# First feed-forward overlapped with the last pair of heads, its normalisations moved from VectorE to ScalarE and GpSimd

## The edit

The last pair is written out instead of going through `pair`. The tokens of the first batch are normalised and transposed inside it; the first two `gate_up` steps are issued among its scores; all silus come behind its last exponential. `down(0)` goes ahead of the last `project_out`, whose two halves now take a bank each. VectorE keeps the statistics and the products; ScalarE applies the norms as `rstd * x - mean * rstd` and multiplies the tokens with the core's mask; GpSimd computes root and shift and adds the normed result to x; VectorE sums the masked tokens in one reduction. GpSimd's wait for `late` is gone; ScalarE waits for it in batch 2.

```diff
 # TensorE
-            for g in range(ALL):
+            for g in range(ALL - 1):
                 pair(g)
...
+            g = ALL - 1
+            for kt in range(4):
+                for c in ((1, 0) if kt + 1 < 4 else (1,)):
+                    scores(g, kt + 1, c)
+                for c in range(CHUNKS):
+                    weigh(g, kt, c)
+                if kt == 0:
+                    sum_keys(g - 1)
+                if kt == TURN_X:
+                    transposed_x(B)
             pe.wait_ge(consts_done, 4)
...
+            gate_up(0, 0)
+            scores(g, 5, 1)
+            pe.wait_ge(exps, PER_PAIR * g + unit(3, 0) + 1)
+            gate_up(0, 1)
+            scores(g, 6, 1)
+            weigh(g, 4, 1)
+            weigh(g, 5, 1)
+            scores(g, 7, 1)
+            weigh(g, 6, 1)
+            weigh(g, 7, 1)
+            pe.wait_ge(ms_free, 1)
+            gate_up(0, 2)
+            pe.wait_ge(ms_free, 2)
+            gate_up(0, 3)
+            pe.wait_ge(exps, PER_PAIR * ALL)
+            gate_up(0, 4)
+            release[0] = release[1] = (ms_free, 3)
+            sum_keys(g)
+            pe.wait_ge(ms_free, 4)
+            gate_up(0, 5)
+            tokens(1)
+            down(0)
+            for half in range(2):
+                project_out(B - 1, half)
+            for b in range(1, B):
                 for k in range(2 * FT):
-                    if k == TOKENS_AT and b > 0:
+                    if k == TOKENS_AT:      # now 5, was 4
                         tokens(b + 1)
...
 # ScalarE
+            gate(0, 0)
+            gate(0, 1)
+            gate(0, 2)
+            gate(0, 3)
+            drain_av(g, 1)
+            gate(0, 4)
+            drain_sums(g)
+            gate(0, 5)
+            normalise_ffn_tokens(1)
+            drain_tokens(1)
+            normalise_ffn_tokens(2)
+            normalise_down(0)
+            for half in range(2):
+                normalise_last_out(half)
+            for b in range(1, B):
                 for k in range(2 * FT):
...
+                    gate(b, k)
+                    if k == 2 and b > 1:
+                        normalise_down(b - 1)
+                if b == 2:
+                    act.wait_ge(late_loaded, DMAS)
+                if b > 1:
+                    mask_own(b - 2)
+                normalise_ffn_tokens(b + 2)
...
 # GpSimd
-            pool.wait_ge(attended, 2 * B)
-            pool.wait_ge(late_loaded, DMAS)
...
+            def add_down(b):
+                roots_and_shifts(TILES)
+                pool.wait_ge(down_read, b + 1)
+                x = x_all[:, b * TILES:(b + 1) * TILES, :]
+                nc.gpsimd.tensor_tensor(x, x, y[:], ALU.add).then_inc(ffn_added, 1)
...
 # VectorE
             for b in range(1, B):
-
-                moments(TILES, tile, half_ready)
-                gated(b, 0)
-                less_mean()
-                gated(b, 1)
-                add_outputs(b - 1)
-                for k in range(2, 2 * FT):
+                if b > 1:
+                    down_statistics()
+                    dve.wait_ge(xn_ready, B + b + 2)
+                    negated_moments(TILES)
+                for k in range(2 * FT):
                     gated(b, k)
+                if b > 1:
+                    pick_own(b - 2)
...
                 if b == B - 1:
                     own_tokens(0)
-                tokens(b + 2)
+                ffn_statistics(b + 2)
+                if b < B - 1:
+                    dve.wait_ge(*((normed, 2 * B) if b == 1 else (down_read, b)))
+                negated_moments(TILES)
```

More of the change, by code:

```diff
@@ L80 @@
 SPARE = 3
-TOKENS_AT = 4
+TOKENS_AT = 5
 STEPS1 = GROUPS * TILES // 2
@@ L95 @@
 OWN_IN_STEP = {14: 1}
+MASK_IN_STEP, PICK_IN_STEP = {2: 2, 7: 3}, {4: 2, 9: 3}
 OWN_MOMENTS_AT, OUTPUTS1_AT = 12, 2
@@ L263, in block_program @@
         wide = [st[:, 0], st[:, 1], ms[:]]
+        wide_of = lambda b, k: wide[(2, 0, 2, 0, 1, 0)[k]] if b == 0 else wide[k % 3]
+        gates_of = lambda b, f: outT[:, (ALL + f) % SLOTS] if b == 0 else hT[:, f]
         half1 = [av[:, 0:CH], av[:, CH:T]]
@@ L462, in transposed_x @@
                 for half in range(2):
-                    to = take(half, by=(xT_ready, 2 * b + half + 1))
+                    to = take(half, by=(xT_ready, 2 * b + half + 1) if (b, half) != (B, 1) else (turned_done, 1))
                     for i in range(4):
@@ L591, in project_out @@
                 else:
-                    to = take(0)
+                    to = take(half, by=(normed, 2 * b + half + 1))
                 for p in range(PAIRS):
@@ L669, in tokens @@
                 pe.wait_ge(xn_ready, B + n + 1)
-                if n == 0:
+                pe.wait_ge(turned_done, n)
+                if n == 1:
                     pe.wait_ge(av_free, 2 * ALL)
                 else:
-                    pe.wait_ge(turned_done, n)
-                if n >= 2:
                     pe.wait_ge(down_read, n - 1)
@@ L684, in gate_up @@
                     pe.wait_ge(turned_done, b + 1)
-                if 2 * FT * b + k >= 3:
+                if b > 0:
                     pe.wait_ge(ms_free, 2 * FT * b + k - 2)
                 for r in range(2):
-                    mm = nc.tensor.matmul(wide[k % 3][:, r * CH:(r + 1) * CH], wf[:, r * FT + f, :],
+                    mm = nc.tensor.matmul(wide_of(b, k)[:, r * CH:(r + 1) * CH], wf[:, r * FT + f, :],
                                           xT[:, b % 2, c * CH:(c + 1) * CH], start=True, stop=True)
@@ L699, in down @@
                     for i in range(TILES):
-                        mm = nc.tensor.matmul(av[:, i * P:(i + 1) * P], hT[:, f, i * P:(i + 1) * P], wf[:, 2 * FT + f, :],
+                        mm = nc.tensor.matmul(av[:, i * P:(i + 1) * P], gates_of(b, f)[:, i * P:(i + 1) * P], wf[:, 2 * FT + f, :],
                                               start=(f == 0 and i % 4 == 0), stop=(f == FT - 1), skip_group_check=True)
@@ L703, in down @@
                             mm.then_inc(ms_dve, 1)
-            sum_keys(ALL - 1)
-            tokens(0)
+            g = ALL - 1
[8 more added lines that the diff above has]
+                    transposed_x(B)
             pe.wait_ge(consts_done, 4)
-            pe.wait_ge(exps, PER_PAIR * ALL)
             for k in range(2):
                 pe.wait_ge(*release[k])
-            for b in range(B):
+            gate_up(0, 0)
[23 more added lines that the diff above has]
+            for b in range(1, B):
                 for k in range(2 * FT):
-                    if k == TOKENS_AT and b > 0:
+                    if k == TOKENS_AT:
                         tokens(b + 1)
                     if (b, k) == (1, 2):
-                        pe.wait_ge(*release[0])
+                        for half in range(2):
+                            pe.wait_ge(*release[half])
                     gate_up(b, k)
[L720 to L724, removed]
                 down(b)
@@ L996, in drain_x @@
                     act.wait_ge(full_act, full.next())
-                    copy(xT[:, b % 2, half * CH:(half + 1) * CH], bank[half]).then_inc(xT_ready, 1)
+                    copy(xT[:, b % 2, half * CH:(half + 1) * CH], bank[half]).then_inc(
+                        xT_ready if (b, half) != (B, 1) else turned_done, 1)
             def drain_out(b, half):
@@ L1075, in _, with gate @@
             high_differences(1)
-            for g in range(ALL):
+            for g in range(ALL - 1):
                 pair(g)
-            drain_av(ALL - 1, 1)
-            drain_sums(ALL - 1)
             done = Tally(ms_act)
             def drain_tokens(n):
-                act.wait_ge(turned_full, n + 1)
+                act.wait_ge(turned_full, n)
                 copy(xT[:, n % 2], av[:]).then_inc(turned_done, 1)
-            drain_tokens(0)
-            for b in range(B):
+            def gate(b, k):
+                act.wait_ge(ms_act, done.next())
+                nc.scalar.activation(sg[k % 3], wide_of(b, k)[:, 0:CH], ACT.Silu).then_inc(sg_ready, 1)
@@ new lines, in normalise_ffn_tokens, with normalise_last_out, normalise_down @@
+            def normalise_ffn_tokens(n):
+                b = n % B
+                normalised(TILES, lambda i: x_all[:, b * TILES + i, :], lambda i: xn[:, n % 2, i, :], xn_ready)
+            def normalise_last_out(half):
+                if half == 0:
+                    act.wait_ge(ffn_added, 1)
+                normalised(4, lambda i: bank[half][:, i * P:(i + 1) * P], lambda i: y[:, 4 * half + i, :], normed)
+            def normalise_down(b):
+                if b > 0:
+                    act.wait_ge(*((ffn_added, b) if b > 1 else (attended, 2 * B)))
+                normalised(TILES, lambda i: av[:, i * P:(i + 1) * P], lambda i: y[:, i, :], down_read)
@@ new lines, in mask_own @@
+            def mask_own(b):
+                act.wait_ge(ffn_added, b + 1)
+                if b > 0:
+                    act.wait_ge(own_picked, b)
+                for i in range(TILES):
```

(135 more changed lines are left out.)

14 lines of the change are left out of this document (7 added, 7 removed).

## What the kernel has to compute

```python
# x: (4, 1024, 128). ln = layer norm without weights
x = x + ln(attn0(ln(x)))      # 16 heads of 64, rotary, causal
x = x + ln(ffn0(ln(x)))       # 384 wide: (silu(x wg) * (x wu)) wd, integer weights / 127
x = x + ln(attn1(ln(x)))      # 16 heads of 8, not causal, bias, inner residual
x = x + ln(moe1(ln(x)))       # attention over the batch, then 8 experts, top 2
```

## Where the time went without the edit

| | |
|---|---|
| measured, median of 3 | 1565.88 us |
| profiled execution | 1561.49 us |
| its span (slowest core) | 1559.7 us |
| busy: PE, DVE, ACT, POOL | 1359.3, 1129.0, 681.6, 943.6 us |
| 1080 to 1110 us: PE busy, granted clock | 19.41 of 30 us, 0.72 |
| 1110 to 1140 us | 23.60 of 30 us, 0.94 |
| 1170 to 1200 us | 20.52 of 30 us, 0.94 |
| 1200 to 1230 us | 18.53 of 30 us, 0.77 |

### Its profile

One profiled execution on the slowest core, in us unless ns is written; L12 is line 12 of the kernel. 1 busy time (PEld: TensorE's weight loads), 2 busy tenths in 40 slices (PEclk: granted clock), 3 DMA queues, 4 the chain that ended last, 5 costly groups with the idle time before them and its releaser, 6 DMA issues. The chain is left out here.

```text
span 1559.7 us, 27848 instructions; the slowest of 8 cores (1548.1 to 1559.7 us)
## 1 busy us (share of the span) xinstructions
PE 1359.3 (87%) x10568; PEld 795.3 (51%) x10568; DVE 1129.0 (72%) x1891; ACT 681.6 (44%) x972; POOL 943.6 (61%) x732
## 2 busy tenths in 40 slices
PE   3699999999999999999999999998687578988296
PEld 1255545556645555665555566554464344544164
DVE  4788898887798888779888877972468776553623
ACT  1145545554455554444554444454112345675032
POOL 2178877887678887768887876888233533420000
PEclk8699999999999999999999999999799789999588
DMA  3001100100000100000100000101040000000000
GB/s 112 4 7 31 29 20 21 36 24 20 20 21 20 33 27 21 20 21 20 36 24 20 24 21 21 36 17 44 14 152 1 0 1 1 2 1 2 0 0 8
DMA packets 19972, 36.37 MB, mean 23 GB/s; under 512 B 3904, under 2 KB 13824, under 8 KB 19456
## 3 DMA queue, kind: packets, MB, share of 16 engines
q1 hardware_dynamic: 19840, 34.59, 7.6%
HBM read 33.50 MB, written 0.52 MB: 22 GB/s over the span
## 5 line engine op out<-in xcount | busy, mean ns | idle before, releaser
L1268 POOL TENSOR_TENSOR area<-area 128x640 f32<-128x640 f32 (+5 forms) x256 | 335.6, 1337 | 2.7 <-ACT area L1035 2.5
L538 PE MATMUL st<-ops 64*128 64x512 f32 (+3 forms) x2304 | 278.5, 359 | 27.9 <-ACT area L1035 17.0
L1497 DVE TENSOR_REDUCE mxs<-ms 128x2 f32<-128x1024 f32 (+3 forms) x283 | 237.0, 866 | 75.2 <-PE ms L503 69.7
L1035 ACT ACTIVATE area<-st 128x1024 f32<-128x1024 f32 (+3 forms) x256 | 198.4, 806 | 199.8 <-PE st L538 105.7
L538 PEld LDWEIGHTS st<-ops 64*128 64x128 f32 x2304 | 194.9, 186 | 155.8 <-issue 126.1
L1393 DVE TENSOR_TENSOR extra<-ms,area 128x1024 f32<-128x1024 f32 x128 | 153.8, 1221 | 73.5 <-PE ms L474 72.9
L1228 POOL TENSOR_TENSOR rstd<-var,neghalf 128x8 f32<-128x8 f32 (+3 forms) x34 | 52.1, 1531 | 255.9 <-DVE var L1410 255.8
L564 PE MATMUL av<-area 128*64 128x512 f32 (+3 forms) x1024 | 198.4, 502 | 2.2 <-ACT area L1035 2.2
L1268 POOL TENSOR_TENSOR area<-area,p_more 128x768 f32<-128x768 f32 (+3 forms) x128 | 172.5, 1368 | 1.1 <-ACT p_more L1035 1.1
L962 ACT ACTIVATE ops<-area 128x1024 fp32r<-128x1024 f32 x96 | 101.5, 1057 | 107.2 <-DVE area L1393 77.1
L1497 DVE TENSOR_REDUCE mxs<-st 128x2 f32<-128x1024 f32 (+2 forms) x101 | 121.1, 1203 | 34.2 <-PE st L495 17.9
(11 more groups left out here) (192 smaller groups left out, 2432.3 us busy)
## 6 DMA issues: line engine op xcount, KB each, us to landing
area<-inverse SPq DMA_DIRECT2D x64, 256.0 KB, 3.9
area<-wmoe SPq DMA_DIRECT2D x8, 514.0 KB, 11.1
w<-wl SPq DMA_DIRECT2D x32, 128.0 KB, 2.1
w<-wl SPq DMA_DIRECT2D x32, 64.0 KB, 1.8
rows<-area SPq DMA_DIRECT2D x128, 2.0 KB
area<-late SPq DMA_DIRECT2D x1, 1622.5 KB, 8.5
x_all<-x_in SPq DMA_DIRECT2D x1, 1536.0 KB, 14.8
area<-rope SPq DMA_DIRECT2D x1, 1024.0 KB, 11.7
```

The lines of the kernel that those rows point to most:

```text
L538: last[h] = nc.tensor.matmul(st_pair[c][:, h, a - c * CH:CH], k[r], q[r, a:z], start=(kt == 0 and n == 0), stop=(n == len(products) - 1), ...
L1035: nc.scalar.activation(p0[(TILES * g + kt) % SPARE][:, :, a:z], st_pair[c][:, :, a - c * CH:CH], ACT.Exp, scale=SCALE0).then_inc(exps, 1)
L1268: done = nc.gpsimd.tensor_tensor(total[:, cols], total[:, cols], this[:, cols], ALU.add)
L1497: last = nc.vector.tensor_reduce(columns[:, c if i >= 4 else 2, :, i], source[:, :, off:off + width], AX.X, ALU.max)
```

## A guess before measuring

No engine is full; a 132 us chain of waits from VectorE's statistics to the first query matmul was taken as the bound. Earlier projection, back-to-back halves and shorter batches give 28 us: 1565.9 - 28 = 1538 us, 8 in 10 between 1527 and 1551.

## Measured

Run time went down by 2.6%.

The changed kernel takes 1525.33 us, median of 4 runs, beside 1564.78 us for the kernel before on the same chip: ratio 0.9737, 95% interval 0.9686 to 0.9789. The profiled execution has spans of 1516.6 to 1522.5 us on its eight cores; before they were 1548.1 to 1559.7 us. Runs in which one half of the cores is held at a lower clock are left out of all ratios; where the medians of all runs and the ratio disagree by a few us, the ratio is the one to read.

What follows compares the result with a forecast made beforehand.

Steps and rivals of the forecast that it cites:

- the change acts only between the last exponential and the second attention: Claimed all gain lies in the 132 us of waits from VectorE's statistics (1092.63 us) to the first query matmul (1224.41).
- The stage was forecast at 28 us to the queries: Feed-forward up to the second attention: queries begin near 1196 instead of 1224.41 us, 28 us sooner.
- The last output projection: Before the batch loop: expected at about 1115 us, only 3 us earlier than 1118.16, still waiting for the last pair's sums.
- the first down product, placed ahead: Batch 0's down product: counted as already done behind the last output projection, part of what is won there.
- both halves of the projection: Last output projection: halves of 8.98 us each run back to back, so batch 1 begins near 1133 us.
- GpSimd's dropped wait for the second layer's weights: Behind the last output projection: GpSimd no longer waits for the weights, a wait of 8.48 us before.
- Batches 1 and 2: Feed-forward loop: each of batches 1 to 3 takes 19 to 20 us instead of 23.7, TensorE's own work near 18.
- From the last down product to the queries: End of the feed-forward: last down ends near 1192 us, queries begin near 1196.
- masks and picks inside the second attention: Second attention: they cost or give nothing that the forecast could see.
- The strongest way to the other side: Feed-forward: ScalarE's fixed order makes batches wait for roots; 28 us each, projection at 1130, total about 1575 us; no separate chance.

## Afterwards

### Why the prediction was wrong

The main cause of the gain is not in the feed-forward stage. With the order of VectorE's reads alone changed in the old kernel it took 1543.37 us, 19 us under the kernel before beside it; with that order undone in the new kernel it took 1552.44 us, 11 us under the kernel before. So of the 30 us that these two runs give, nearly two thirds came from reading two more TensorE results ahead of the small steps of a layer norm, inside the first attention, and one third from everything that the change is named after. In the traces of the kernels themselves the split is 21.2 us ahead of the last pair of heads and 11.3 us from there on.

- **That the change acts only between the last exponential and the second attention: wrong, and the step that failed the forecast.** Its sum put everything ahead of that at nothing. But the change also moves a call that every pair of heads makes, in which VectorE reads row maxima out of two sets of TensorE's results. Where the moments of a layer norm are made, this call had stood behind an aggregate, a variance and a negated mean (0.64, 1.65 and 0.78 us), and the next pair's scores could not start in the bank that was still to be read. Nine pairs of the kernel before took 1.8 to 3.4 us longer each than in the kernel after, 22 us together on the core read.
- **Two of the small steps cost more than they work.** The variance of 128x8 numbers took 1.65 us where it began early in an operation of GpSimd, and 0.17 us where it began as one was ending. The Trainium skill (SBUF — State Buffer, section "SBUF: two separate sides") says that VectorE in its two-port modes and GpSimd take a shared pair of ports as an exclusive lock, the loser blocking for the other's whole instruction. By that rule the small step waits for GpSimd to end, and the trace agrees: GpSimd's 2.10 us operation began at 219.47 and ended at 221.57 us, the variance step began at 219.95 and ended at 221.60.
- **The wait grew through the clock, on some cores.** In the first of these pairs the score matmuls waited 1.58 us on core 0. From within that wait on, 222.6 to 230.0 us, the granted clock was 0.77, against 1.00 in the kernel after, and the same six score matmuls took 1.40 and not 0.90 us. On another core the wait was 1.55 us and the clock stayed at 1.00; the pair took 33.1 us there, 34.3 on core 0, and 30.9 in the kernel after. So 2.2 us of the loss in this pair are the wait and 1.2 the clock.
- **The stage was forecast at 28 us to the queries and brought 17.4 us** (155.6 us from the last pair's first exponential before, 138.2 after, on the cores read; 17.8 us in the mean over all cores), in these steps:
  - The last output projection was expected 3 us earlier than before and came 3.5 us later after the last pair began. The last scaled heads were ready at 1092.92 us, but the first down product, placed ahead, held TensorE from 1088.31 to 1096.5 us, at a granted clock of 0.64 in that stretch; the sum had put it at no cost there.
  - Behind it the forecast was right in kind: both halves of the projection ran back to back, in 14.3 us to the gates of batch 1, where 18 were expected. It had priced them at 8.98 us each, from a row with a granted clock of 0.82; the second half of the kernel before took 7.41 us. At 1.00 both took about 7. What GpSimd's dropped wait for the second layer's weights brought was not tried apart.
  - Batches 1 and 2 took 18.1 and 18.2 us (expected 19 to 20), close to TensorE's own work, estimated at 18. Batch 3 took 24.2 us: the core's own tokens of batch 0 are masked (2.4 us) and summed (1.9 us) ahead of batch 3's silus and products. With both taken out of there batch 3 took 19.0 us.
  - From the last down product to the queries 4 us were expected and 10.5 measured: mask, pick, norm of the own tokens, and the norm of the next batch's tokens, all ahead of the copy that the queries need. With mask and pick of batch 2 moved here this stretch took 14.95 us, and the queries began at 1181.81 instead of 1181.83 us.
- **That masks and picks inside the second attention cost or give nothing: not borne out.** From the first query matmul to the end the kernel takes 340.7 us, 335.3 before (6.5 us more in the mean over all cores). Of this 2.8 us lie before the first maxima matmul, where ScalarE now norms the eight tiles of the last down product (2.95 us) ahead of its splitting of the keys; that this is the reason is read from the order and was not tried. The first masking there (2.44 us) comes behind that norm, and what it costs was not measured. Nor is the rest explained.
- **The strongest way to the other side did not come**, in which ScalarE's fixed order of silus, norms and masks makes every batch wait: batches 1 and 2 still ran at TensorE's pace, and what batch 3 waited for were mask and pick, not roots.

Two misses partly cancelled: 19 to 21 us that the forecast did not see, and some 17 us too much for the stage with all that follows it (28 expected, 11.3 in the mean over the cores). That the result lies only 13 us under the forecast is luck. The cores of the kernel after also lie closer together, which takes another 5 us off the slowest.

### What to carry to other kernels

In a diff that is named after one stage, read first the lines in loops that run everywhere: here it was a call that every pair of heads makes. An engine's in-order list should put the reads that free another engine's banks ahead of its own bookkeeping, however short that looks, and it is worth pricing the bookkeeping from the row in which the neighbour is busy. Work that every route to the next stage needs is not hidden by being moved from one batch to another: with the mask and the pick taken out of it batch 3 was 5 us shorter, and the queries began at the same time.

### What was not expected of the hardware

- One VectorE step on 128x8 numbers took 0.17 us or 1.65 us by how much of GpSimd's running operation was still to come: in all nine such stretches on core 0 of the kernel before, those with 128x4 numbers among them, it ended 0.02 to 0.04 us after that operation.
- Where a VectorE and a GpSimd product of 128x1024 numbers overlapped, the one that began second grew in the two cases read here. With VectorE's ahead it took 1.47 us and GpSimd's 3.37; with GpSimd's ahead that took 2.36 us and VectorE's 3.13. In one and the same kernel, with the small steps put between the two reads, core 7 showed the first and core 0 the second, and the pair took 30.9 and 33.1 us.
- A single wait of 1.6 us in a stream of matmuls that had kept TensorE busy for 95% of the time was followed by a stretch at the lower level of the clock (granted clock 0.77 over 7.4 us). The Trainium skill (TensorE: Matmul & The Clock Gate, section "HAM oscillation — how this bites in real kernels") tells of waits for DMA between groups of matmuls that send the clock down each time. Here the wait was for VectorE, and the trace agrees for core 0 but not for all cores: the clock fell in pair 13 of the kernel before on core 0, which took 34.3 us, and not on core 5, which took 33.1. The cores of this kernel end 11.6 us apart, those of the kernel after 5.9 us.
- The dips differ by chip: on the one that ran four of the changed kernels, pairs 10 and 18 took 37.4 to 37.9 us on most cores of the second die, in kernels that took 36.7 to 36.8 us for them on the first.
